# Row one-hots with 16-bit neighbours, a centring left to GpSimd, a PSUM copy moved to VectorE

### Which function is being tuned?

```python
def _layernorm(x, axis=-1, eps=1e-05):
    m = jnp.mean(x, axis=axis, keepdims=True)
    v = jnp.var(x, axis=axis, keepdims=True)
    return (x - m) / jnp.sqrt(v + eps)

def reference(x, src, dst, ...):        # x: 50000 x 64 float32
    h = jnp.maximum(_layernorm(x, axis=-1), 0.0)          # the first norm
    x = x + _L0_gnn_ref(h, edge_index, ...)               # edge MLP, summed by row
    h = jnp.maximum(_layernorm(x, axis=-1), 0.0)
    x = x + _L1_gnn_ref(h, ..., src, dst)                 # neighbour sums, MLP, batch norm
    return x
```

### What was edited?

`row_hot` gets the order [128 rows, 18 edges] in place of [17 edges, 128 rows]. Before, the compared field was broadcast along the innermost dimension; now ScalarE first copies the field into `row_of` (18 values beside each other, the last one zero), and VectorE compares it with a counter that is written out in full (`iota_wide`, made once). All three operands are then float16 with neighbouring elements in the innermost dimension. TensorE reads its weights out of `row_hot` at a step of 18 elements. GpSimd centres all 8 rows per partition (before: 6, and VectorE the other 2). VectorE, not ScalarE, copies the transposed block out of PSUM. TensorE transposes before it packs.

```diff
-                row_hot = t("row_hot", [128, RAW * P], 2, F16)
+                EVEN = RAW + RAW % 2
+                row_hot = t("row_hot", [128, P * EVEN], 2, F16)
+                iota_wide = t("iota_wide", [128, P * EVEN], 1, F16)[0]
+                row_of = t("row_of", [128, EVEN], 2, F16)
...
-                            G.tensor_tensor(groups(centred[q][:, :], D)[:, 0:ON_POOL], groups(xin[q][:, :], D)[:, 0:ON_POOL],
-                                            mean[q][:, 0:ON_POOL].unsqueeze(2).to_broadcast([128, ON_POOL, D]),
+                            G.tensor_tensor(groups(centred[q][:, :], D), groups(xin[q][:, :], D),
+                                            mean[q][:, :].unsqueeze(2).to_broadcast([128, SUBS, D]),
                                             ALU.subtract).then_inc(centred_done, 1)
...
                             wait_from(dve, pack_done, b - 1)
-                            V.tensor_tensor(groups(row_hot[q % 2][:, :], P),
-                                            f[:, :, 1:2].to_broadcast([128, RAW, P]),
-                                            iota_h[:, :].unsqueeze(1).to_broadcast([128, RAW, P]),
-                                            ALU.is_equal).then_inc(row_hot_ready, 1)
+                            dve.wait_ge(rows_moved, b + 1)
+                            V.tensor_tensor(groups(row_hot[q % 2][:, :], EVEN),
+                                            row_of[q % 2][:, :].unsqueeze(1).to_broadcast([128, P, EVEN]),
+                                            groups(iota_wide[:, :], EVEN), ALU.is_equal).then_inc(row_hot_ready, 1)
...
+                        def keep_cols(b, q, turn):
+                            dve.wait_ge(cols_turned, b + 1)
+                            V.tensor_copy(h0_cols[:, bass.ds(b * TW, TW)], banks[4 + q % 2][:, :]).then_inc(cols_kept, 1)
...
-                        rounds(dve, [(0, sum_columns), (3, variance), (1, centre_rest), (0, row_hots)], BLOCKS)
+                        rounds(dve, [(0, sum_columns), (3, variance), (5, keep_cols), (0, row_hots)], BLOCKS)
...
-                                last = nc.tensor.matmul(banks[q][:, 0:CT * K], row_hot[q % 2][:, n * P:(n + 1) * P],
+                                last = nc.tensor.matmul(banks[q][:, 0:CT * K], row_hot[q % 2][:, :].rearrange("p (m n) -> p n m", n=EVEN)[:, n, :],
...
-                        rounds(pe, [(0, pack), (4, turn_cols)], BLOCKS)
+                        rounds(pe, [(4, turn_cols), (0, pack)], BLOCKS)
...
+                        def move_rows(b, q, turn):
+                            act.wait_ge(raw_loaded[q], 16 * (turn + 1))
+                            wait_from(act, row_hot_ready, b - 1)
+                            A(row_of[q % 2][:, 0:RAW], groups(raw[q][:, :], FIELDS)[:, :, 1], ACT.Copy).then_inc(rows_moved, 1)
...
-                        rounds(act, [(0, scale_mean), (3, log_variance), (1, square), (1, move), (3, invert), (3, normalise), (4, store),
-                                     (5, keep_cols)],
+                        rounds(act, [(0, move_rows), (0, scale_mean), (3, log_variance), (1, square), (1, move), (3, invert), (3, normalise), (4, store)],
                                BLOCKS)
```

More of the change, by code:

```diff
@@ L473, in prepare @@
                 raw = t("raw", [128, RAW * FIELDS], RING, F16)
-                row_hot = t("row_hot", [128, RAW * P], 2, F16)
+                EVEN = RAW + RAW % 2
+                row_hot = t("row_hot", [128, P * EVEN], 2, F16)
+                iota_wide = t("iota_wide", [128, P * EVEN], 1, F16)[0]
+                row_of = t("row_of", [128, EVEN], 2, F16)
+                rows_moved, wide_made = s("rows_moved"), s("wide_made")
                 tile_hot = t("tile_hot", [128, RAW * CT], 2, F16)
@@ L492, in prepare @@
                      "normed_done", "unpacked"))
-                cols_turned, cols_kept, rest_centred = s("cols_turned"), s("cols_kept"), s("rest_centred")
-                ON_POOL = 6
+                cols_turned, cols_kept = s("cols_turned"), s("cols_kept")
                 from_sub_ready, local_turned, local_moved, local_stored = (
@@ L505, in load_raw @@
                             wait_from(sp, row_hot_ready, b - RING + 1, passed_sp)
+                            wait_from(sp, rows_moved, b - RING + 1, passed_sp)
                             start = sp.value_load(block_start[0:1, bass.ds(b, 1)], min_val=0, max_val=E)
@@ L511, in load_x @@
                             wait_from(sp, centred_done, b - RING + 1, passed_sp)
-                            wait_from(sp, rest_centred, b - RING + 1, passed_sp)
                             if is_last(b):
@@ L577, in sum_columns @@
                             V.tensor_reduce(mean[q][:, :], groups(xin[q][:, :], D), AX.X, ALU.add).then_inc(sum_done, 1)
[L579 to L584, removed]
                         def variance(b, q, turn):
@@ L589, in variance @@
                              .then_inc(var_done, 1)
+                        def keep_cols(b, q, turn):
+                            dve.wait_ge(cols_turned, b + 1)
+                            V.tensor_copy(h0_cols[:, bass.ds(b * TW, TW)], banks[4 + q % 2][:, :]).then_inc(cols_kept, 1)
+                        V.memset(row_of[0][:, :], 0.0).then_inc(wide_made, 1)
+                        V.memset(row_of[1][:, :], 0.0).then_inc(wide_made, 1)
+                        V.tensor_copy(groups(iota_wide[:, :], EVEN), iota_h[:, :].unsqueeze(2).to_broadcast([128, P, EVEN]))\
+                         .then_inc(wide_made, 1)
+                        dve.wait_ge(wide_made, 3)
                         dve.wait_ge(const_made, 3)
-                        rounds(dve, [(0, sum_columns), (3, variance), (1, centre_rest), (0, row_hots)], BLOCKS)
+                        rounds(dve, [(0, sum_columns), (3, variance), (5, keep_cols), (0, row_hots)], BLOCKS)
+                        dve.wait_ge(cols_kept, BLOCKS)
                         dve.wait_ge(packed_copied, BLOCKS)
@@ L646, in scale_mean @@
                             A(mean[q][:, :], mean[q][:, :], ACT.Copy, scale=1.0 / D).then_inc(mean_done, 1)
+                        def move_rows(b, q, turn):
+                            act.wait_ge(raw_loaded[q], 16 * (turn + 1))
+                            wait_from(act, row_hot_ready, b - 1)
+                            A(row_of[q % 2][:, 0:RAW], groups(raw[q][:, :], FIELDS)[:, :, 1], ACT.Copy).then_inc(rows_moved, 1)
                         def square(b, q, turn):
                             act.wait_ge(centred_done, b + 1)
-                            act.wait_ge(rest_centred, b + 1)
                             wait_from(act, var_done, b - RING + 1)
@@ L681, in store @@
                                           groups(normed[q][:, :], D)).then_inc(stored[q], 16)
-                        def keep_cols(b, q, turn):
-                            act.wait_ge(cols_turned, b + 1)
-                            A(h0_cols[:, bass.ds(b * TW, TW)], banks[4 + q % 2][:, :], ACT.Copy).then_inc(cols_kept, 1)
                         act.preload_act_table_set(EXP_LN_SET)
-                        rounds(act, [(0, scale_mean), (3, log_variance), (1, square), (1, move), (3, invert), (3, normalise), (4, store),
-                                     (5, keep_cols)],
+                        act.wait_ge(wide_made, 3)
+                        rounds(act, [(0, move_rows), (0, scale_mean), (3, log_variance), (1, square), (1, move), (3, invert), (3, normalise), (4, store)],
                                BLOCKS)
-                        act.wait_ge(cols_kept, BLOCKS)
                         for q in range(RING):
```

### What did one profiled run look like?

One profiled execution on the slowest core, in us unless ns is written; L12 is line 12 of the kernel. 1 busy time (PEld: TensorE's weight loads), 2 busy tenths in 40 slices (PEclk: granted clock), 3 DMA queues, 4 the chain that ended last, 5 costly groups with the idle time before them and its releaser, 6 DMA issues. The chain is left out here.

```text
span 1984.3 us, 37799 instructions
## 1 busy us (share of the span) xinstructions
PE 1434.5 (72%) x10165; PEld 1071.7 (54%) x10165; DVE 1060.7 (53%) x3259; ACT 975.3 (49%) x2310; POOL 1072.2 (54%) x1151
## 2 busy tenths in 40 slices
PE   0033337999999999999999994665656656556556
PEld 0022225777777777777777774443433434434434
DVE  4899992555555555555555554443343343443344
ACT  0188885776677677677767773111111111111144
POOL 0388874454444445444444542776666666666600
PEclk9999999999999999999999997777777777777765
DMA  1255544444554454455445453222222222222159
GB/s 34 61 130 124 128 102 115 124 119 118 129 135 111 122 133 122 114 130 134 113 123 131 125 124 73 58 56 54 47 53 54 46 54 53 47 54 52 27 198 320
DMA packets 435914, 200.77 MB, mean 101 GB/s; under 512 B 382586, under 2 KB 408711, under 8 KB 435867
## 3 DMA queue, kind: packets, MB, share of 16 engines
q1 hardware_dynamic: 343384, 142.00, 27.6%
q0 software_dynamic: 28224, 32.57, 9.1%
q10 hardware_dynamic: 64258, 25.65, 4.5%
HBM read 131.49 MB, written 55.79 MB: 94 GB/s over the span
## 5 line engine op out<-in xcount | busy, mean ns | idle before, releaser
L821 POOL DMA_INDIRECT fast_gathered<-h_table,fast_gather_i x441 | 423.1, 959 | 473.3 <-PE bank L963 295.7
L1180 POOL DMA_INDIRECT fast_gathered<-h_neighbours_table,fast_index_i x441 | 427.2, 969 | 197.3 <-POOL fast_index_i L1176 105.2
L1080 ACT ACTIVATE fast_h<-bank,b_s 128x384 f32<-128x384 f32 (+1 forms) x490 | 299.7, 622 | 179.0 <-PE bank L990 141.5
L1241 PE MATMUL node_sums<-twice,fast_self_rows 128*64 128x128 f32 x784 | 139.3, 425 | 275.6 <-DMA fast_gathered<-h_neighbours_table,fast_index_i 271.6
L1241 PEld LDWEIGHTS node_sums<-twice,fast_self_rows 128*64 128x64 f32 x784 | 120.9, 222 | 313.7 <-issue 286.3
L1272 ACT ACTIVATE fast_z_in<-node_sums 128x512 f32<-128x512 f32 x49 | 29.3, 597 | 519.1 <-PE node_sums L1247 519.1
L1087 ACT ACTIVATE fast_h<-fast_h 128x384 f32<-128x384 f32 (+1 forms) x490 | 263.8, 558 | 0.0
L1226 DVE BATCH_NORM_STATS2 z_stats<-z_t (+1 forms) x48 | 33.3, 694 | 390.1 <-ACT z_t L1283 390.1
L999 PE MATMUL bank<-fast_h,w_s 128*128 128x384 f32 (+1 forms) x490 | 236.2, 564 | 2.8 <-ACT fast_h L1087 1.9
L1247 PE MATMUL node_sums<-fast_hot,fast_gathered 128*64 128x256 f32 (+1 forms) x980 | 222.1, 456 | 0.0
L1034 PE MATMUL node_sums<-fast_message,fast_hot 128*128 128x80 f32 x1568 | 200.9, 276 | 0.0
(11 more groups left out here) (234 smaller groups left out, 2579.1 us busy)
## 6 DMA issues: line engine op xcount, KB each, us to landing
fast_local<-local_rows SPq DMA_DIRECT2D x49, 576.0 KB, 5.4
h_neighbours_table<-fast_h_rows SPq DMA_DIRECT2D x49, 320.0 KB, 6.1
fast_self_rows<-h_neighbours_table SPq DMA_DIRECT2D x49, 320.0 KB, 3.3
h_table<-prep_normed ACTq DMA_DIRECT2D x49, 256.0 KB, 2.7
fast_own_rows<-h_table SPq DMA_DIRECT2D x49, 256.0 KB
fast_own_cols<-h_cols SPq DMA_DIRECT2D x49, 256.0 KB
x_plus_h<-fast_total SPq DMA_DIRECT2D x49, 256.0 KB, 6.4
finish_resid<-x_plus_h SPq DMA_DIRECT2D x49, 256.0 KB, 4.3
```

Source lines behind the costliest of these rows:

```text
L821: pool.indirect_dma_start(gathered[slot][:, j * D:(j + 1) * D], None, h0_t, bass.IndirectOffsetOnAxis(ap=gather_i[q][:, n:n + 1], axis=0))\
L1080: A(to[at][:, 0:w], psum[:, 0:w], ACT.Exp, bias=b_s[:, :]).then_inc(done, 1)
L1180: pool.indirect_dma_start(gathered[q][:, c * MW:(c + 1) * MW], None, h1_t, bass.IndirectOffsetOnAxis(ap=index_i[q][:, c:c + 1], axis=0))\
L1241: nc.tensor.matmul(banks[6 + q % 2][h * D:(h + 1) * D, k * P:(k + 1) * P], self_rows[q][:, at:at + D], twice[:, :], start=(k == 0), stop=F ...
```

### How long did it take before?

| | |
|---|---|
| median of 3 runs | 1984.86 us (1982.75 to 1986.53) |
| profiled execution, its own time | 1986.7 us |
| span in the trace | 1984.3 us |
| mean granted TensorE clock | 0.894 of full speed |

### What was predicted before the run?

The prediction took VectorE and GpSimd, working in series, to bound prepare: a 3.5 us chain, 3.7 with hand-offs, 0.62 less per block over 49 blocks, 30 us off 1985. It forecast 1955 us, 1938 to 1972 with 8 chances in 10.

### Faster or slower?

The kernel now needs 2.3% less time.

The changed kernel takes 1938.2 us (median of 8 runs, 1935.57 to 1940.17) against 1984.9 us before: ratio 0.9767, 95% interval 0.9756 to 0.9777, or 46.7 us less.

A forecast was written before the change was run, and what follows sets the result against it.

The forecast's parts named there:

- The comparison at twice the rate, about 1.3 us: VectorE's row one-hot in prepare: two elements per step with neighbouring 16-bit operands, 2304 in about 1.3 us, 1.1 less.
- VectorE's round at about 3.2 us: VectorE's work per block in prepare: shorter comparison, 0.65 us centring gone, PSUM copy of about 0.69 added, about 3.2 us.
- the wait that the prediction suspected: VectorE's 128-element centring starts inside GpSimd's and takes 0.65 us, seemingly because the two engines shut each other out.
- GpSimd and VectorE shut each other out: In prepare, GpSimd's spread fields end 0.83 us behind VectorE's one-hot, and the two engines seem to block each other.
- The serial chain at 3.5 us: VectorE and GpSimd per block in series: one-hot 1.3, rest of spread 0.83, centring 1.05, tile one-hot 0.31 make 3.5 us.
- Hand-offs between evenly loaded engines, 3.5 raised to 3.7 us: Per block in prepare: with hand-offs between engines so evenly loaded, 3.7 us was taken instead of the chain's 3.5.
- ScalarE, forecast at 3.3 us per block: ScalarE in prepare: busy 3.7 us per block, loses a copy of about 0.57, gains one of about 0.2, so 3.3.
- The sum: Whole prepare stage: 3.7 us per block, 0.62 less over 49 blocks, is 30 us, giving 1955 us.
- the best case of 3.4: Pace per block in prepare: at best 3.4 us, at worst 4.05.

### Why was the prediction right, and where its size was off?

The main cause of the gain is that VectorE's comparison for the row one-hots goes two elements per step once all three operands are float16 with neighbours: 1.35 us for 2304 elements, where it took 2.41 for 2176. VectorE set the pace of this stage, without a gap before and after, so about 1.06 us per block came off it, and 46.7 us off the kernel.

- **The comparison at twice the rate, about 1.3 us: right.** With nothing changed but the counter laid at every second element, it took 2.55 us and the kernel 1997.4 us against 1986.9 before; so the neighbours in every operand carry the gain, not the new layout or the moved work. The Trainium skill, in "VectorE: DVE Perf Modes", section "What auto-detection actually checks", says that the engine takes this mode of two elements if every tensor is 16-bit with a step of one, up or down. The two runs (1.35 and 2.55 us) agree.
- **VectorE's round at about 3.2 us, the centring exchanged for the PSUM copy at no cost: right.** It measures 3.28, with 0.60 for the copy from start to start in the place of 0.57 for the centring. The centring's record held the wait that the prediction suspected: where GpSimd was idle beside them, the same two rows took 0.20 us from start to start, so about 0.37 of the 0.57 was a wait for GpSimd that the profile counts as busy. Work and wait went together with the centring.
- **GpSimd and VectorE shut each other out: right.** In the kernel with the PSUM copy put back on ScalarE, where the spread fields started first, they took 0.97 us and the comparison 2.14; in the changed kernel, where the comparison is first, it takes 1.35 and they 1.91. The Trainium skill's "SBUF — State Buffer", section "Who interferes with whom", says that a VectorE instruction with two SBUF inputs contends with a GpSimd instruction that reads SBUF, and that the order of issue decides which one is blocked. The traces agree, with the four times above.
- **The serial chain at 3.5 us: too long.** It added the recorded durations of the comparison, the rest of the spread fields, the centring and the tile one-hot. Records overlap at their ends: the tile one-hot begins 0.12 us before the centring's record ends, and the next comparison 0.22 us after the tile one-hot's start. From start to start the chain fits into the 3.28 us of VectorE's round and added nothing to it. How short it could be was not measured.
- **Hand-offs between evenly loaded engines, 3.5 raised to 3.7 us: the step that failed.** There were none to pay: VectorE is busy 50.00 of 50 us in the steady stretch, its records are no longer than elsewhere, and the trace shows no wait of it there. Its steps work on blocks none, three or five rounds behind the newest, which fits that their inputs are ready; no run changed these distances. ScalarE, forecast at 3.3 us per block, takes about 3.24: with the PSUM copy on it its round was 3.71 us, 0.47 of it the copy. That is only some 0.04 us below VectorE's 3.28.
- **The sum:** 49 blocks of 0.62 us were to be 30 us; measured are 48 intervals of 1.044 us, 50.1, less 1.4 at a later start and 2.0 at the end of the stage, 46.7 us. The pace of 3.27 us lies beyond the best case of 3.4 that the prediction allowed. That 1938.2 us still lies within the range, 0.2 us from its lower edge, is owed in part to the 3.4 us lost at the stage's two ends, which the prediction did not have: that part is luck.

The moves are worth something only behind the comparison, and together. With the new row one-hots alone the kernel took 1955.4 us against 1986.9 before, two thirds of the gain: ScalarE, with the rows' copy added to the PSUM copy, bounded at 3.65 us per block on average. With the centring also given to GpSimd but the PSUM copy still on ScalarE it took 1953.1 us, the same within the measurement (ratios to before 0.984 and 0.9833, intervals overlap). With the PSUM copy on VectorE but the centring still split it took 1966.8 us, worse than with neither, since VectorE's round was 3.86 us. Both together give 1938.2 us. The order of transposing and packing on TensorE was not tried by itself; it is the old one in the first of these kernels and the new one in the others.

### What carries over to other kernels?

Before a VectorE operation with two tensors is moved elsewhere, look at the innermost step of each operand: a broadcast or a stride in one of them halved the rate here, and a small copy on another engine (0.21 us) bought 1.06 us per block. When that shifts the bound, count the next engine's round before moving work: here one move alone brought nothing that could be measured or cost 11 us, both together brought some 15. A further cut of VectorE's round alone would find ScalarE some 0.04 us per block below, an estimate from the rounds of 3.28 and 3.24 us. A record's length can hold a wait for another engine, and the profile counts it as busy: two rows of centring took 0.65 us beside GpSimd's centring and 0.27 without it, so compare a record with the same shape elsewhere. In a software pipeline whose steps lie whole rounds apart, take the longest engine's round from start to start, and add hand-offs only where the rows show a wait.

### What did the runs show that was not expected?

TensorE's reads of the one-hots at a step of 18 elements are slower than at a step of one. The groups by form, before and after (busy us, mean ns of one):

```profile
L621 PEld LDWEIGHTS bank<-prep_spread,prep_row_hot 128*128 128x128 f16 x833 | 26.1, 104 | 164.1 <-issue 96.1 <-DVE prep_row_hot L569 67.9
```

```profile
L627 PEld LDWEIGHTS bank<-prep_spread,prep_row_hot 128*128 128x128 f16 x833 | 55.8, 164 | 84.3 <-issue 46.6 <-DVE prep_row_hot L573 37.6
```

The busy time of these loads doubled, 30 us in sum, at full granted clock in both. The mean is 163 ns also with the new row one-hots alone, where TensorE packs first as before, so the order on TensorE is not the cause. It cost next to nothing: TensorE is busy 33 of 50 us here, VectorE shows no wait for these products, and GpSimd waits for it 1.3 us in the whole stage. What it costs with TensorE nearer to the bound was not tried.

Of the stage's 1.4 us later start, 0.4 is there at its first transfer (77.47 for 77.09 us). The other 1.0 fits a wait of GpSimd's: one of its counters, made while VectorE writes out the wide counter (1.64 us), takes 2.51 us for 1.52 before, and VectorE's first sum waits for GpSimd's counters. No run took this apart.
